# Cross-attention's second score group directly behind the first, maxima spread over the step and over two bank pairs at the seam, small vector operations on GpSimd

### What is the reference?

```python
h = _ln(x, g1, be1)
x = _attn(h, h, Wq1, Wk1, Wv1, Wo1, bo1) + x          # x: (16, 256, 128)
h = _ln(x, g2, be2)
x = _attn(h, context, Wq2, Wk2, Wv2, Wo2, bo2) + x    # context: (16, 1601, 96)
h = _ln(x, g3, be3)
y = h @ Wp + bp
a, gate = (y[..., :FF_HID], y[..., FF_HID:])          # FF_HID = 512
x = a * jax.nn.gelu(gate, approximate=False) @ W2 + b2 + x
```

### What does the change do?

The score group 1 of a cross step stands directly behind group 0, ahead of the values of the step before. The eight maxima get new places, two of them between the high and the low products of a value group. For the first cross step they alternate between psA and psS from the fourth on, and its keys are projected into psB. The output projection of the last self-attention step writes to psM and psO, behind the first score group. The last joining of psO and psM is split in halves, with the copy on ScalarE. Two low parts of turned operands and two additions of epsilon go from VectorE to GpSimd, and the splitting of the feed-forward weights comes one step earlier. The order of some preparatory work in the self-attention steps changes as well.

```diff
@@ -246,7 +246,7 @@
-        maxima_at = {"V5": 0, "K1": 1, "V0": 2, "S3": 3, "V1": 4, "V2": 5, "S5": 6, "V3": 7}
+        maxima_at = {"S1": 0, "V5": 1, "K1": 2, "V0": 3, "V1": 4, "S4": 5, "V2": 6, "S5": 7}
...
@@ -303,7 +303,7 @@
-        f1.ops = [psB[:, 0:BANK], psB[:, BANK:2 * BANK]]
+        ops = [[psB[:, 0:BANK], psB[:, BANK:2 * BANK]], [psM[:, :], psO[:, :]]]
...
@@ -345,9 +346,13 @@
 
+        def max_bank(s, c):
+
+            return psA if s == 0 and c >= FREE_A and (c - FREE_A) % 2 == 0 else psS
+
         def key_bank(s, j):
 
-            return psS if s == 0 else f2.stbuf[ring_of["keys", s, j] % 2]
+            return psB if s == 0 else f2.stbuf[ring_of["keys", s, j] % 2]
 
...
@@ -513,9 +518,10 @@
                     pe.wait_ge(f1.exp_done, 2 * NS + 1)
+                    pe.wait_ge(f2.s_used, f2.C)
                 else:
-                    pe.wait_ge(f1.acc_done, 2 * (NS + f1.L) + 1)
-                    pe.wait_ge(f1.ev_rdy, NS + 3)
+                    pe.wait_ge(f1.acc_done, 2 * (NS + f1.L) - 1)
+                    pe.wait_ge(f1.ev_rdy, NS + 2)
 
             def project_k(f, s, j):
...
@@ -525,6 +531,9 @@
+                else:
+                    pe.wait_ge(f1.acc_done, 2 * (KEYS[j] - 2 + f1.L) + 3)
+                    pe.wait_ge(f1.ev_rdy, KEYS[j] + 2)
                 wH, wL, wE = (wk[a][s % 2] for a in range(3))
                 terms = [(wH, cA[0]), (wL, cA[0]), (wH, cA[1]), (wE, cE[0]), (wE, cE[1])]
                 for i, (w, c) in enumerate(terms):
...
@@ -546,8 +555,12 @@
-                if n:
+                if s or 0 < c < FREE_A:
                     pe.wait_ge(f.s_used, n)
+                elif c > FREE_A:
+                    pe.wait_ge(f.s_used, n - 1)
+                elif c == FREE_A:
+                    pe.wait_ge(f1.exp_done, 2 * NS + 1)
                 if c == 0:
...
@@ -657,35 +670,42 @@
                 if hh == 1:
                     last.then_inc(f.av_done, 1)
 
-            def values(f, s, g):
+            def values_high(f, s, g):
 
                 gg, par = f.G * s + g, at(s)[3]
-                b = gg % 3
-                n = len(f.groups[g])
                 pe.wait_ge(f.exp_done, 2 * gg + 2)
                 if g == 0:
                     if s == 0:
-                        pe.wait_ge(f1.o_sb, NS + 2)
-                        pe.wait_ge(f.q_lo, 2)
+                        pe.wait_ge(f1.acc_done, 2 * (NS + f1.L) + 1)
+                        pe.wait_ge(f1.ev_rdy, NS + 3)
                     else:
                         pe.wait_ge(f.o_sb, s)
                         pe.wait_ge(f.o_sum, s)
                     if s % NP == 0:
                         pe.wait_ge(f.cv_rdy, s // NP + 1)
-
-                def product(v, w, probs, first=False, last=False):
-
-                    for i, (k, rows) in enumerate(f.groups[g]):
-                        for bank, r in ((psO, slice(0, LOW)), (psM, slice(LOW, rows))):
-                            done = mm(bank[0:w, :].rearrange("p (h q) -> p h q", h=2), v[r, k, 0:w],
-                                      tile_of(probs, r, i), start=first and g == 0 and i == 0,
-                                      stop=last and g == f.G - 1 and i == n - 1)
-                    return done
-
-                product(cv[0][par], CT + 1, XH[b], first=True)
-                product(cv[1][par], CT, XH[b])
+                value_product(f, g, cv[0][par], CT + 1, XH[gg % 3], first=True)
+                value_product(f, g, cv[1][par], CT, XH[gg % 3])
+
+            def values_low(f, s, g):
+
+                gg, par = f.G * s + g, at(s)[3]
                 pe.wait_ge(*low_done(gg))
-                product(cv[0][par], CT + 1, XL[b], last=True).then_inc(f.av_done, 1)
+                value_product(f, g, cv[0][par], CT + 1, XL[gg % 3], last=True).then_inc(f.av_done, 1)
+
+            def value_product(f, g, v, w, probs, first=False, last=False):
+
...
@@ -695,6 +715,9 @@
+                elif s == NS - 1:
+                    pe.wait_ge(f2.q_hi, 2)
+                    pe.wait_ge(f2.q_lo, 2)
                 elif hh == 1:
...
@@ -762,12 +785,12 @@
-                    if s - 1 in KEYS:
-                        pe.wait_ge(f2.k_lo, KEYS.index(s - 1) + 1)
                     if (s - 1, "end") in early_max:
                         pe.wait_ge(f2.s_used, early_max[s - 1, "end"] + 1)
                     self_max(f, s + 1)
                 early_maxima(s, "scores")
+                if s - 1 in KEYS:
+                    pe.wait_ge(f2.k_lo, KEYS.index(s - 1) + 1)
...
@@ -830,23 +850,31 @@
+                    project_o(f1, NS - 1, 1, 0)
+                    project_o(f1, NS - 1, 1, 1)
                     project_k(f, 1, 0)
-                else:
+                score_tiles(f, s, 1)
+                maxima("S1")
+                if s:
                     values(f, s - 1, 5)
-                maxima("V5")
-                score_tiles(f, s, 1)
-                if s:
+                    maxima("V5")
                     values(f, s - 1, 6)
                 if more:
                     project_k(f, s + 1, 1)
+                if s == 0:
+                    maxima("V5")
                 maxima("K1")
                 for g in range(2, 6):
                     score_tiles(f, s, g)
                     maxima("S%d" % g)
                     if not more and g == 3:
                         side_products(f, s)
-                    values(f, s, g - 2)
-                    maxima("V%d" % (g - 2))
+                    values_high(f, s, g - 2)
+                    if g < 4:
+                        maxima("V%d" % (g - 2))
+                    values_low(f, s, g - 2)
+                    if g >= 4:
+                        maxima("V%d" % (g - 2))
                     if g == 3 and s in turned_at:
                         ring_free(ring_of["turned", s])
                         (prepare if s == 2 else ff_transpose)(*((f, 1) if s == 2 else (0,)), turn_bank(s))
...
@@ -928,17 +956,15 @@
                 self_step(f1, s)
+            early_maxima(NS, "products")
             project_o(f1, NS - 2, 0, 0)
             project_o(f1, NS - 2, 0, 1)
-            early_maxima(NS, "products")
+            early_maxima(NS, "values")
             self_values(f1, NS - 1, 1, 0)
-            early_maxima(NS, "values")
             self_values(f1, NS - 1, 1, 1)
 
             pe.wait_ge(cst_pool, 4)
             pe.wait_ge(wprod_sb, 2 * H // WG)
-            project_o(f1, NS - 1, 1, 0)
-            project_o(f1, NS - 1, 1, 1)
             turn_max(f2, 0)
             for s in range(NS):
                 cross_step(f2, s)
...
@@ -1177,10 +1205,13 @@
-            divided(f1, NS - 1, 1)
-
             for s in range(NS):
                 cross_step(f2, s)
+            act.wait_ge(f2.av_done, f2.G * NS)
+            act.wait_ge(f2.op_ps, NS - 1)
+            for hh in range(2):
+                c = slice(hh * NQ, (hh + 1) * NQ)
+                nc.scalar.activation(osb[0:CT + 1, c], psO[0:CT + 1, c], ACT.Copy).then_inc(f2.o_sb, 1)
...
@@ -1431,7 +1478,11 @@
-                join_values(f, s)
+                w = f.DV + 1
+                for hh in range(2):
+                    dve.wait_ge(f.o_sb, NS + hh)
+                    c = slice(hh * NQ, (hh + 1) * NQ)
+                    nc.vector.tensor_tensor(osb[0:w, c], psM[0:w, c], osb[0:w, c], ALU.add).then_inc(f.o_sum, 1)
...
@@ -1751,6 +1805,22 @@
+            def turned_low(f, b, par):
+
+                pool.wait_ge(f.hT_rdy, b + 1)
+                pool.sem_inc(pool_on, 1)
+                pool.wait_ge(f.kh_rdy, b + 1)
+                nc.gpsimd.tensor_tensor(kT[1][par][:, :], hT[par][:, :], f32(kT[0][par][:, :]),
+                                        ALU.subtract).then_inc(f.kl_rdy, 1)
+
+            def ff_turned_low(b):
+
+                pool.wait_ge(ff.hh_rdy, b + 1)
+                pool.sem_inc(pool_on, 1)
+                pool.wait_ge(ff.h_rdy, b + 1)
+                nc.gpsimd.tensor_tensor(ff_hT[1][b][:, :], ff_h[:, :], f32(ff_hT[0][b][:, :]),
+                                        ALU.subtract).then_inc(ff.hT_rdy, 1)
+
             def cross_step(f, s):
 
...
@@ -1766,20 +1836,24 @@
                 cross_low(f, s, 3)
                 if s == PREPC:
                     split_keys(f, 1, 2)
                 cross_low(f, s, 4)
+                if s == 0:
+                    norm_factor(f, 1)
+                if s == 2:
+                    turned_low(f, 1, 1)
+                if s == PREPF + 2:
+                    ff_turned_low(0)
                 if s < PREPC:
                     split_values(f, 1, s)
                 if s == PREPC - 1:
                     split_values(f, 1, s + 1)
-                if s == 0:
-                    norm_factor(f, 1)
+                if s == PREPC + 1:
+                    ff_split_weights(0)
+                if s == PREPC + 2:
+                    ff_split_weights(1)
                 if s == PREPF:
                     ff_norm_factor(0)
                     ff_start_sum(0)
...
```

(126 more changed lines are left out.)

### Where does the old version spend its time?

How to read it: one execution, slowest core, us unless ns; L and a number is a source line. 1 busy time by engine, 2 the same in 40 slices (tenths; PEclk the granted TensorE clock), 3 DMA queues, 4 the chain that set the end, 5 groups by cost and what they waited for, 6 DMA issues and landing times. The chain is left out here.

```text
span 498.8 us, 11943 instructions; the slowest of 8 cores (493.8 to 498.8 us)
## 1 busy us (share of the span) xinstructions
PE 461.7 (93%) x4738; PEld 390.8 (78%) x4738; DVE 343.8 (69%) x504; ACT 332.9 (67%) x483; POOL 325.3 (65%) x352
## 2 busy tenths in 40 slices
PE   6899998988978998999999999999988998999997
PEld 6789997866767877788788778877777877787886
DVE  3687777773677677777767677776777667776444
ACT  2578886653656676776767677675746776776762
POOL 4459888362747594957779995777857593954651
PEclk9999999997899999999999999999989999999999
DMA  8953004200000000000000000000000000000000
GB/s 183 177 117 55 1 1 108 74 3 0 1 1 1 1 2 1 2 2 3 1 1 1 1 1 3 2 1 1 1 1 1 1 2 1 2 2 1 1 1 22
DMA packets 15794, 9.80 MB, mean 20 GB/s; under 512 B 11260, under 2 KB 14460, under 8 KB 15740
## 3 DMA queue, kind: packets, MB, share of 16 engines
q1 hardware_dynamic: 15308, 8.90, 8.2%
q10 hardware_dynamic: 432, 0.14, 0.1%
HBM read 8.77 MB, written 0.26 MB: 18 GB/s over the span
## 5 line engine op out<-in xcount | busy, mean ns | idle before, releaser
L1703 POOL TENSOR_TENSOR XL<-XF,XH 124x1024 fp32r<-124x1024 f32 x64 | 153.5, 2405 | 42.9 <-ACT XH L1061 40.9
L1220 DVE TENSOR_REDUCE mx<-psS 128x2 f32<-128x804 f32 x128 | 127.3, 994 | 78.4 <-PE psS L561 78.4
L1060 ACT ACTIVATE XF<-psA 124x1024 f32<-124x1024 f32 (+1 forms) x57 | 55.1, 966 | 42.1 <-PE psA L617 42.0
L1060 ACT ACTIVATE XF<-psB 124x1024 f32<-124x1024 f32 (+1 forms) x55 | 53.0, 964 | 35.3 <-PE psB L617 35.2
L680 PE MATMUL psO<-XH,cvH 64*97 64x512 f32 x208 | 67.7, 399 | 0.7 <-DVE osb L1278 0.7
L680 PE MATMUL psM<-XH,cvH 60*97 60x512 f32 (+1 forms) x208 | 67.9, 400 | 0.0
L680 PE MATMUL psO<-XL,cvH 64*97 64x512 f32 x208 | 66.1, 391 | 1.0 <-POOL XL L1703 1.0
L680 PE MATMUL psM<-XL,cvH 60*97 60x512 f32 (+1 forms) x208 | 66.3, 392 | 0.0
L680 PE MATMUL psM<-XH,cvL 60*96 60x512 f32 (+1 forms) x208 | 66.2, 392 | 0.0
L680 PE MATMUL psO<-XH,cvL 64*96 64x512 f32 x208 | 66.1, 391 | 0.0
L1751 POOL TENSOR_TENSOR xacc<-osum,xacc 128x256 f32<-128x256 f32 x30 | 29.5, 982 | 55.0 <-issue 49.3
(11 more groups left out here) (249 smaller groups left out, 1253.4 us busy)
## 6 DMA issues: line engine op xcount, KB each, us to landing
c_in<-in_ctxN SPq DMA_DIRECT2D x2, 558.0 KB
wvo<-in_wo SPq DMA_DIRECT2D x1, 512.0 KB, 12.2
raw_a<-in_wo SPq DMA_DIRECT2D x2, 256.0 KB, 7.1
raw_b<-in_wqT SPq DMA_DIRECT2D x2, 256.0 KB, 5.5
raw_b<-in_wkT SPq DMA_DIRECT2D x4, 128.0 KB, 3.7
raw_b<-in_wkT SPq DMA_DIRECT2D x8, 64.0 KB, 3.6
wqk<-in_wp SPq DMA_DIRECT2D x1, 512.0 KB, 5.3
cA_in<-in_ctxT SPq DMA_DIRECT2D x2, 200.5 KB
```

What stands on the lines that cost most here:

```text
L1060: nc.scalar.activation(group_of(XF[b], g), src, ACT.Exp).then_inc(f.exp_done, 1)
L1220: nc.vector.tensor_reduce(mx[:, :, :].rearrange("p (h t) c -> p h t c", h=2)[:, :, c % NT, c // NT], halves(psS)[:, :, 0:SW], AX.X, ALU.ma ...
L1703: nc.gpsimd.tensor_tensor(lo, full, f32(hi), ALU.subtract).then_inc(f.pp_rdy, 1)
```

### How fast was the old version?

| | before |
|---|---|
| time, median of 3 | 501.22 us (500.31 to 502.12) |
| profiled execution | 500.62 us, its span 498.8 us |
| TensorE busy | 461.7 us, 93% |
| TensorE weight loads | 390.8 us, 78% |
| VectorE busy | 343.8 us, 69% |
| ScalarE busy | 332.9 us, 67% |
| GpSimd busy | 325.3 us, 65% |
| largest group of GpSimd | XL from XF and XH, 64 of 2405 ns |
| chunk maxima of VectorE | 128 of 994 ns |

### What happened to the run time?

The edit saved 4.2% of the run time.

The changed kernel takes 479.72 us (median of 4 runs, 478.84 to 480.85) beside 500.76 us of the kernel before on the same chip. The ratio is 0.9578, 95% interval 0.9546 to 0.9609: 4.2% or about 21 us faster. One execution of a kernel further down (501.2 us beside 481.1 to 481.9) fell into a slower state of the chip and is left out of its median.

A forecast was written before the change was run, and what follows sets the result against it. TensorE, busy 93% of the span, was taken to set the pace, so only idle time and clock could be won. Seam 5 us, later steps 2 and the rest 0.5 sum to 7.5: 501.2 - 7.5 = 493.7 us, range 488.5 to 499.5.

The forecast's parts named there:

- The rest (small work moved to GpSimd, split copy at the end) may give 0.5 us.: Outside the seam and the later steps' waits: small work moved to GpSimd and a split copy at the end, 0.5 us.
- the single bank pair: At the seam: one pair of banks for all maxima holds TensorE, a wait of 4.5 us over 100 to 165.
- 2 us of these 7: Later cross-attention steps: of about 7 us TensorE waits for maxima and exponentials, the new order wins 2 us.
- sooner work for ScalarE: Later cross-attention steps: the second score group ahead of the values gives ScalarE work sooner; part of the 2 us.
- The seam: 2 us idle, 2 us clock, 1 us for the wait of the first step.: Between the two attentions: two bank pairs overlap products with reduction, output projections fill a wait; 5 us won.
- The strongest way to the other side: Seam blocked by the first psA maximum, clock low longer, GpSimd 0.3 us late in 16 steps: about 505 us; slower 0.10.

### Why was the prediction wrong, point by point?

**The main cause.** The largest part of the 21 us is small VectorE work that was held up by GpSimd. The changed small work alone, in the kernel before, brings 502.2 us to 489.8 (ratio 0.9748). Small work means here two additions of epsilon to a variance, two low parts of turned operands, the place of two sets of normalised rows and the step of the weight splitting. In the kernel before an addition of epsilon on 2 numbers per partition took 1.86 us in two places, where the same instruction takes 0.17 us elsewhere; the low parts of two turned operands took 2.3 us for 0.42, and the first half of the normalised rows 1.68 for 0.34. The addition in step 10 of cross-attention ended at 362.81 us, and the GpSimd low part beside it, of 2.40 us, at 362.80. VectorE executes in order, so the next maximum started late, and TensorE, which needs the bank pair of the maxima, stood idle for up to 1.90 us. What shows the cause, for the additions: with the two additions alone turned into a reduction of two numbers, on the same engine, in the same place, behind the same waits, each took 0.16 us while GpSimd's instruction ran, and the kernel was 5.2 us faster (ratio 0.9897).

The Trainium skill, page "SBUF — State Buffer", section "Who interferes with whom", says that VectorE and GpSimd share one pair of ports, that it is locked for a whole instruction, and that the loser "fully blocks". By that rule, the trace agrees: 1.86 us for 0.17. It names `tensor_scalar` among those that can take the pair, as instructions with two SBUF inputs do against a GpSimd instruction that reads SBUF, and `tensor_reduce` as one that never contends; here the first took 1.86 us and the second 0.16 beside the same GpSimd instruction.

**"The rest (small work moved to GpSimd, split copy at the end) may give 0.5 us."** This is the step that failed: 0.5 us counted, about 11 us measured for the small work by the steps; the end of the kernel, with the split copy, stayed as long as it was (39.4 and 39.6 us). I priced the small work by its size. Its price was the rest of the GpSimd instruction that it ran into, and it was paid by TensorE. The page showed totals and mean durations of large groups only; the longest wait of TensorE, 1.9 us, which stood in the lists for the seam and for the later steps, was its mark, and I took it for an effect of the single bank pair. Of the 4.3 us of waits for maxima listed in the later steps, 3.2 were two holes behind small work: 1.90 behind the addition of step 10 and 1.29 behind the low part of step 12.

**"2 us of these 7" in the later steps.** I counted 2 us of the 7 us that TensorE waits there for maxima and exponentials. Steps 1 to 14 went from 315.0 to 298.8 us, 16.2 us. Small work is about 9 of them. The order of score groups and maxima is the other 7: with it put back the regular step is 21.7 us, with it changed 21.2. The sign was right, the size was not: I took 2 of the 7 us listed. The list has only the longer waits. TensorE's whole idle time in these steps, as the median of the cores, is 16.0 us before, 9.0 with the small work alone and 4.8 after; so 4 of the 7 us of the order are idle time, and 3 are time in which it is busy. A product pair that follows a wait takes 0.45 us where the others take 0.35, and step 14, 21.7 us before, takes 20.3 with the maxima spread. The mechanism was right in part. I had credited the second score group with sooner work for ScalarE. With it alone put back the kernel takes 481.6 us, which is not distinguishable from 479.7; the trace gives it 2.2 us, and the waits for exponentials do not come back. They do, with 2.6 us, when the places of the maxima are put back as well; those places and what went back with them are worth the other 4.9 us.

**The seam: 2 us idle, 2 us clock, 1 us for the wait of the first step.** The first turn of cross-attention, the moment at which TensorE turns the first row maxima, came 2.2 us earlier. That agrees with the idle time. The clock gave nothing: the granted clock still fell to 0.79 and 0.53 at the seam, and from 90 to 150 us the cores lost 2.8 us of clock on average where they had lost 1.7. The profile before was of a core that lost 5.1 us there; five of the eight lost none, so there was less to win than that core showed. The wait of 1.9 us in the first step did go, but because of the epsilon addition, as the reduction in its place shows (step 0 fell from 22.9 to 21.2 us).

**The strongest way to the other side** had the clock low for longer at the seam and GpSimd delivering low parts late by 0.3 us in each step. The first came in a small measure: all eight cores have a stretch at the lower clock at the seam after, three of eight before. The second did not: after, TensorE waits 0.2 us in all for such parts between 195 and 455 us. GpSimd had room: it is busy 69% of the span.

**What stays open.** Of the small work only the additions were tested with the engine and the place unchanged. For the low parts and the normalised rows the same holding is argued from their durations and from their ends, 0.3 us or less behind the end of a GpSimd low part; moving the low parts also took a wait for ScalarE out of VectorE's queue. The shares do not simply add: put back into the changed kernel, the small work cost 5.4 us and the order 5.5, against 21 in all, as the two additions then met no long GpSimd instruction and took 0.17 us. Step 9 came down by 1.1 us with the small work and rose by 2.1 when it was put back, with TensorE waiting for GpSimd's low part (0.8 and 1.1 us), which fits the weight splitting; that was not tried by itself. The two bank pairs at the seam were not taken apart from the other edits there.

### What carries over to other kernels?

Look for instructions whose duration differs from place to place: a longest of 1.86 us beside a median of 0.17 in one line is a finding, however small the line's total. Where GpSimd runs long instructions, keep small `tensor_scalar` and two-input SBUF work of VectorE out of the chain that feeds TensorE: give it to GpSimd itself, put it behind the work that TensorE waits for, or write it as a reduction. When TensorE waits for a ring of one buffer, price each wait in its own step, with the restart and the clock behind it, and not as a share of the listed total.

### What did the runs show of the hardware?

- A VectorE `tensor_scalar` on 128x2 took 1.85 to 1.88 us in step 10 on all eight cores and in step 0 on seven (1.45 on the other) while a GpSimd `tensor_tensor` from SBUF ran, and 0.17 us otherwise. A reduction (0.16 us) and the aggregation of statistics (0.25 us for two) ran beside the same instruction unhindered.
- It works the other way too: the GpSimd `wstL` of 128x128 took 1.48 us while VectorE's XL of 1.22 us ran, and 0.45 to 0.46 us in the cross-attention steps of the changed kernel with the small work put back, where it did not meet one. In the changed kernel the addition of epsilon of step 10, now on GpSimd, took 1.26 us while VectorE's XL of 1.23 us ran, and TensorE did not wait for it.
- A single hole of 1.90 us in the middle of dense work was followed by a stretch at the lower clock (0.50, then 0.66 in the next 2 us) on all eight cores, and step 10 was another 1.2 us longer with it. A hole of like length in step 0 (1.87 us) was followed by full clock on six cores, the one of the page among them.
- A change of the queues' phase can hide such a cost: put back into the changed kernel, the same addition of epsilon took 0.17 us, since it met the gap of 0.28 us between two GpSimd instructions.
